# Making the basis parts of the edges inside the first edge pass instead of the node stage

**Trace summary.** The page is one execution under the profiler, slowest core; times in us unless marked ns, Lnnn a source line. Parts: engine busy times, 40 slices in busy tenths (PEclk is TensorE's granted clock), DMA queues, the critical chain, the costliest instruction groups (busy, mean ns, idle before and its releaser), DMA issues. The chain is left out here.

```text
span 11959.2 us, 193193 instructions
## 1 busy us (share of the span) xinstructions
PE 8163.0 (68%) x43972; PEld 6409.7 (54%) x43973; DVE 6864.6 (57%) x16238; ACT 5145.4 (43%) x16950; POOL 5005.9 (42%) x5222
## 2 busy tenths in 40 slices
PE   4767677777767777776677768963666666665658
PEld 3666566666656666666566658952333333333336
DVE  6555555555555555555555568872555554554448
ACT  4444444444444444444444441142554544444446
POOL 1444444444444444444444437715333344444440
PEclk7777777777777777777777778986778777777779
DMA  6222222222222222222222216652222222222224
GB/s 207 62 63 65 64 61 63 64 63 63 63 64 63 63 62 64 64 60 62 61 64 66 62 54 215 213 106 67 75 74 75 76 77 76 77 79 78 76 75 151
DMA packets 971813, 967.54 MB, mean 81 GB/s; under 512 B 452750, under 2 KB 788750, under 8 KB 971662
## 3 DMA queue, kind: packets, MB, share of 16 engines
q0 software_dynamic: 225792, 385.65, 12.4%
q1 hardware_dynamic: 512032, 346.40, 10.4%
q10 hardware_dynamic: 233936, 234.90, 5.8%
HBM read 677.57 MB, written 288.65 MB: 81 GB/s over the span
## 5 line engine op out<-in xcount | busy, mean ns | idle before, releaser
L742 POOL DMA_INDIRECT e_g_src<-table_src,e_idx x1568 | 1497.9, 955 | 3396.9 <-DVE e_msg L1002 2592.6
L781 PE MATMUL e_ps_t<-ident,e_m 128*128 128x128 f32 (+1 forms) x7840 | 1620.9, 357 | 1750.9 <-ACT e_m2t L874 1059.5
L2011 POOL DMA_INDIRECT f_e<-table,f_src x1568 | 1485.8, 948 | 2086.6 <-DVE sums L2170 994.7
L781 PEld LDWEIGHTS e_ps_t<-ident,e_m 128*128 128x128 f32 (+1 forms) x7840 | 1208.3, 181 | 1980.7 <-ACT e_m2t L874 1142.6
L742 POOL DMA_INDIRECT e_g_dst<-table_dst,e_idx x1568 | 1488.2, 949 | 477.6 <-issue 477.6
L2070 PE MATMUL f_ps_a<-sums 128*128 128x384 f32 x3936 | 1635.2, 564 | 28.8 <-issue 27.3
L2059 PE MATMUL f_ps_w<-f_w,f_hidden 64*128 64x192 f32 x3936 | 551.3, 407 | 1210.6 <-DVE sums L2170 578.5
L893 ACT ACTIVATE e_ps_v<-e_ps_v 128x128 f32<-128x128 f32 x392 | 102.7, 262 | 2517.3 <-remote 2214.4
L2070 PEld LDWEIGHTS f_ps_a<-sums 128*128 128x128 f32 x3936 | 821.1, 220 | 651.5 <-issue 345.8
L1001 DVE TENSOR_TENSOR e_mixed_v<-e_ps_v,e_y 128x384 f32<-128x384 f32 x392 | 218.4, 557 | 1614.1 <-ACT logits L895 1019.5
L2059 PEld LDWEIGHTS f_ps_w<-f_w,f_hidden 64*128 64x128 f32 x3936 | 377.3, 222 | 1313.2 <-DVE sums L2170 655.0
(11 more groups left out here) (274 smaller groups left out, 18735.5 us busy)
## 6 DMA issues: line engine op xcount, KB each, us to landing
edge_values<-e_h ACTq DMA_DIRECT2D x392, 330.0 KB
r_h<-edge_values SPq DMA_DIRECT2D x196, 660.0 KB, 4.0
sums<-sums ACTq DMA_DIRECT2D x492, 192.0 KB
e_g_src<-table_src,e_idx POOLq DMA_INDIRECT x1568
e_g_dst<-table_dst,e_idx POOLq DMA_INDIRECT x1568
f_e<-table,f_src POOLq DMA_INDIRECT x1568
f_rbf<-basis SPq DMA_DIRECT2D x492, 48.0 KB
basis<-t_part SPq DMA_DIRECT2D x42, 448.0 KB, 3.1
```

What stands on the lines that cost most here:

```text
L742: pool.indirect_dma_start(out=into[:, r, t, :], out_offset=None, in_=table, in_offset=bass.IndirectOffsetOnAxis(ap=idx[:, r, c:c + 1], axi ...
L781: last = nc.tensor.transpose(ps_t[bank][0:channels, t * P:(t + 1) * P], rows(t), ident[:])
L2011: pool.indirect_dma_start(out=rows_of_units[:, (place * RING + r) * T + t, :], out_offset=None, in_=table, in_offset=bass.IndirectOffsetOn ...
```

**Timings so far.**

- time before, median of 3 runs: 11926.64 us (11925.72 to 11932.48)
- the profiled execution: its own time, its span: 11961.07 us, 11959.2 us
- busy over the span: PE, DVE, ACT, POOL: 8163.0, 6864.6, 5145.4, 5005.9 us
- basis stores in the node stage (basis<-t_part): 42 of 448.0 KB
- granted TensorE clock of the span, mean: 0.766 of full speed

**Task.**

```python
# layer 0, per node: normalise, then two linear maps of scalars and vectors (source and destination tables)
msg_s = (s_n @ Ws_src)[src] + (s_n @ Ws_dst)[dst]
msg_v = einsum('ncx,cd->ndx', v_n, Wv_src)[src] + einsum('ncx,cd->ndx', v_n, Wv_dst)[dst]
# layer 0, per edge: radial weights of the tensor product
w1 = rbf @ W_rbf
m1_s, m1_v = _cg_tp(msg_s, msg_v, y0, y1, w1[...], ...)
# attention logits, values, softmax over destination, sum over edges; then layer 1, which uses rbf again:
h = silu(edge_scalars @ (Wfc1 / sqrt(FC_IN)))
```

**Modification.**

`prepare` now makes the parts of the first 12 groups alone (three pieces of four groups), in one go at its start. `edges` makes the parts of all other groups, one piece (four groups, 256 columns on 128 partitions) in each round of four, for use three rounds later: eight DMAs load it, ACT rounds it in three copies at the ends of groups 0, 1 and 2 of the round, DVE subtracts in groups 1 and 2, and eight DMAs store it. The loop leaves its last three rounds outside instead of its last one. Some tiles of `staircase` move into space in `logits` to make room.

```diff
+PIECE = RING * GROUP * 16 // P
+FIRST_PIECES = 3
 def prepare(...)
-    size = whole.shape[1] // chunks
+    size = FIRST_PIECES * PIECE
...
+            for at in range(lines):
+                sp.dma_start(lines_of(piece, at, bases), rbf_d[:, at * size:(at + 1) * size]).then_inc(piece_in, 16)
             sp.dma_start(gamma_s[:], row(w["gamma_s"])).then_inc(weights, 16)
...
-                wait(sp, left, (c - 2) * 2 + 1)
-                sp.dma_start(piece[:, r, :], whole[:, bass.ds(at, size)]).then_inc(piece_in[r], 16)
-                store_parts(c - 1, 1 - r, at_last)
                 store(c - 2, r)
...
             in_pairs(sp, chunks, body)
+            sp.wait_ge(rounded, 3)
+            for at in range(lines):
+                sp.dma_start(basis_of(basis_d, at * size, size), lines_of(part, at, bases)).then_inc(parts_out, 16)
...
-                    if k == LAST_PART_AT:
-                        remaining_part(c, r, 2)
-                    if not isinstance(c, int) or c < chunks - 1:
-                        if k == WHOLE_AT:
-                            whole_part(c + 1, 1 - r, j + r)
-                        if k == MIDDLE_PART_AT:
-                            remaining_part(c + 1, 1 - r, 1)
...
-                nc.vector.tensor_tensor(remain[:, r, :], piece[:, r, :], part[:, r, 0, :],
-                                        ALU.subtract).then_inc(left, 1)
...
-                nc.vector.tensor_tensor(remain[:, r, :], remain[:, r, :], part[:, r, 1, :],
-                                        ALU.subtract).then_inc(left, 1)
 def edges(...)
...
+            def load_piece(i):
...
+                wait(sp, left, i * 2 - 1)
+                for line in range(lines):
+                    sp.dma_start(lines_of(piece, line, bases),
+                                 bases_d[:, bass.ds(at + line * PIECE, PIECE)]).then_inc(piece_in, 16)
+            def store_parts(i):
...
+                sp.wait_ge(rounded, i * 3 + 3)
+                for line in range(lines):
+                    sp.dma_start(basis_of(rbf_d, at + line * PIECE, PIECE),
+                                 lines_of(parts, line, bases)).then_inc(parts_out, 16)
...
                 wait(sp, radial, u - (RING - 1))
+                if r == 0:
+                    sp.wait_ge(parts_out, (i + 1) * (lines * 16))
                 load_basis(sp, rbf[:, r, :], rbf_d, at, rbf_in[r])
+                if r == 2:
+                    load_piece(i)
+                if r == 3:
+                    store_parts(i - 1)
...
                 keep(u - 1, (r - 1) % RING, 1 - slot, i)
+                if r < 3 and piece_made(i):
+                    round_part(i, r)
+            def round_part(i, k):
+                if k == 0:
+                    act.wait_ge(piece_in, (i + 1) * (lines * 16))
+                    act.wait_ge(parts_out, (i + FIRST_PIECES) * (lines * 16))
+                else:
+                    act.wait_ge(left, i * 2 + k)
+                nc.scalar.activation(parts[:, k, :], piece[:] if k == 0 else remain[:], ACT.Copy).then_inc(rounded, 1)
...
+            def remaining(i, k):
+                dve.wait_ge(rounded, i * 3 + k + 1)
+                subtract(remain[:], piece[:] if k == 0 else remain[:], parts[:, k, :]).then_inc(left, 1)
...
                 heads_sum(x, rx, nx)
+                if r in (1, 2) and piece_made(i):
+                    remaining(i, r - 1)
                 cross_of_third(u)
```

More of the change, by code:

```diff
@@ L148, in staircase @@
     spare_i = sb("spare_i", [1, steps], I32)
-    s_f = sb("s_f", [P, steps])
     spare = sb("spare", [1, steps])
@@ L152, in staircase @@
     passed = room[:, 0:chunks * steps].rearrange("p (c s) -> p c s", c=chunks)
-    u = sb("u", [P, steps])
-    b = sb("b", [P, steps])
+    u, b, s_f = (room[:, n * steps:(n + 1) * steps] for n in range(chunks, chunks + 3))
     slot = sb("slot", [1, steps])
@@ L257, in stack_weight, with lines_of, basis_of @@
         engine.dma_start(stacked[g * n:(g + 1) * n, :], parts[:, part, :]).then_inc(sem, 16)
+def lines_of(tile, a, bases):
+    return tile[a * bases:(a + 1) * bases]
+def basis_of(basis_d, at, size):
+    return basis_d[:, bass.ds(at, size)].rearrange("(m k) n -> k m n", m=3)
 def in_pairs(engine, chunks, body):
@@ L277, in in_pairs_to_last, with prepare @@
         body(chunks - 2 + r, r, chunks // 2 - 1)
-def prepare(nc, rbf_d, basis_d, xn, table_src, table_dst, w, ident, issued):
+def prepare(nc, rbf_d, basis_d, xn, table_src, table_dst, w, ident):
     blocks = xn.shape[0] // P
@@ L285, in prepare @@
     lines = P // bases
-    whole = rbf_d.rearrange("k (a n) -> (k a) n", a=lines)
-    size = whole.shape[1] // chunks
-    assert size * chunks == whole.shape[1]
+    size = FIRST_PIECES * PIECE
     with ExitStack() as ctx:
@@ L294, in sem @@
             return ctx.enter_context(nc.semaphore(f"t_{n}"))
-        piece, remain = sb("piece", [P, 2, size]), sb("remain", [P, 2, size])
-        part = sb("part", [P, 2, 3, size], BF16)
+        piece, remain = sb("piece", [P, size]), sb("remain", [P, size])
+        part = sb("part", [P, 3, size], BF16)
         x = sb("x", [P, 2, CHUNK, D])
@@ L313, in prepare @@
         turned, multiplied, taken = sem("turned"), sem("multiplied"), sem("taken")
-        rounded, left = sem("rounded"), sem("left")
-        loaded, stored, piece_in, parts_out = ([sem(f"{n}{r}") for r in range(2)]
-                                               for n in ("loaded", "stored", "piece_in", "parts_out"))
+        rounded, left, piece_in, parts_out = sem("rounded"), sem("left"), sem("piece_in"), sem("parts_out")
+        loaded, stored = ([sem(f"{n}{r}") for r in range(2)] for n in ("loaded", "stored"))
         n_weights = 3 + 2 * 3 + 4 * 2
@@ L320, in prepare @@
         ROOT_AT = 4
-        LAST_PART_AT, WHOLE_AT, MIDDLE_PART_AT = 1, 2, 5
         xv = xn.rearrange("(c b p) f -> c p b f", b=CHUNK, p=P)
@@ L335, in lanes_of @@
             return P if k < CHUNK else (JOINTS[k - CHUNK][1] - JOINTS[k - CHUNK][0]) * CV
-        def column(engine, c):
-            return c * size if isinstance(c, int) else engine.snap(c * size)
         def copied(n):
@@ L347, in moved @@
             return n * 2 + (3 if not isinstance(n, int) or n < items - 1 else 2)
-        def parted(c):
-            return c * 3 + 1
         block = ctx.enter_context(nc.Block())
@@ L374, in store @@
                 sp.dma_start(dv[c], o[:, r, :, D:2 * D]).then_inc(stored[r], 16)
[L376 to L383, removed]
             def body(c, r, j):
-                at, at_last = column(sp, c), column(sp, c - 1)
                 wait(sp, own, (c - 1) * NORMED)
                 sp.dma_start(x[:, r], xv[c]).then_inc(loaded[r], 16)
-                wait(sp, left, (c - 2) * 2 + 1)
-                sp.dma_start(piece[:, r, :], whole[:, bass.ds(at, size)]).then_inc(piece_in[r], 16)
-                store_parts(c - 1, 1 - r, at_last)
                 store(c - 2, r)
             in_pairs(sp, chunks, body)
-            store_parts(chunks - 1, 1, column(sp, chunks - 1))
+            sp.wait_ge(rounded, 3)
+            for at in range(lines):
+                sp.dma_start(basis_of(basis_d, at * size, size), lines_of(part, at, bases)).then_inc(parts_out, 16)
             store(chunks - 2, 0)
@@ L399, in _ @@
                 sp.wait_ge(stored[r], 32 * (chunks // 2))
-                sp.wait_ge(parts_out[r], 48 * (chunks // 2))
+            sp.wait_ge(parts_out, 16 * lines)
         @block.gpsimd
@@ L408, in _ @@
         def _(act):
[L409 to L416, removed]
             def roots(c):
@@ L454, in body @@
                     move(r, k, po[slot]).then_inc(taken, 1)
-            whole_part(0, 0, 0)
+            act.wait_ge(piece_in, 16 * lines)
+            nc.scalar.activation(part[:, 0, :], piece[:], ACT.Copy).then_inc(rounded, 1)
+            act.wait_ge(left, 1)
+            nc.scalar.activation(part[:, 1, :], remain[:], ACT.Copy).then_inc(rounded, 1)
+            act.wait_ge(left, 2)
+            nc.scalar.activation(part[:, 2, :], remain[:], ACT.Copy).then_inc(rounded, 1)
             roots(0)
-            remaining_part(0, 0, 1)
             copy(0, 0, P)
@@ L490, in _ @@
         def _(dve):
+            dve.wait_ge(rounded, 1)
+            nc.vector.tensor_tensor(remain[:], piece[:], part[:, 0, :], ALU.subtract).then_inc(left, 1)
+            dve.wait_ge(rounded, 2)
+            nc.vector.tensor_tensor(remain[:], remain[:], part[:, 1, :], ALU.subtract).then_inc(left, 1)
             dve.wait_ge(weights, 16 * n_weights)
@@ L513, in body @@
                 assert d.n == SPREADS
-                dve.wait_ge(rounded, parted(c))
-                nc.vector.tensor_tensor(remain[:, r, :], piece[:, r, :], part[:, r, 0, :],
-                                        ALU.subtract).then_inc(left, 1)
                 dve.wait_ge(rooted, c + 1)
@@ L531, in body, with edges @@
                 assert d.n == NORMED
-                dve.wait_ge(rounded, c * 3 + 2)
```

(48 more changed lines are left out.)

**Outcome.** Run time went up by 11.4%.

| | before | after |
|---|---|---|
| time, median | 11920.37 us (10 runs) | 13261.37 us (9 runs) |
| ratio to before, 95% interval | | 1.1144 (1.1121 to 1.1167) |
| span of the profiled execution | 11959.2 us | 13186.8 us |
| first edge pass, first to last first message | 237.8 to 7112.1 us | 185.8 to 8357.8 us |

What follows compares the result with a forecast made beforehand. It found no single engine full in the node stage, expected TensorE to limit it afterwards, and expected edge-pass idle time to take the added work. 11926.6 - 44 (node stage) + 10 (copies) gave about 11893 us, range 11862 to 11935.

Steps and rivals of the forecast that it cites:

- The node stage loses its parts and becomes 44 us shorter: Node stage at the start: 48 us less over 14 chunks, minus about 4 us issue time for eight small loads.
- 12.9 and 9.5: Node stage: us per chunk, about 12.9 before the change and 9.5 forecast after it.
- TensorE was to become the limit: Node stage without the basis parts: TensorE, needing 8.3 us a chunk, was forecast to be the limit.
- The 8 and 6 us of VectorE and ScalarE in a chunk: Node stage without the basis parts: forecast need per chunk, some 8 us on VectorE and 6 on ScalarE.
- Three ScalarE copies a round fit, narrowly: First edge pass: copies of 0.385 us fit ahead of the m1t copies, where ScalarE idles 1.04 or 0.58 us a group.
- The 10 us of the forecast for the copies: First edge pass: likeliest loss from 285 ScalarE copies, a third of 28 us at 0.1 us each.
- VectorE's two subtractions fall ahead of a wait of over 5 us for the logits: First edge pass: two subtractions a round, near 0.4 us each, were to fit ahead of that wait.
- The sixteen small DMAs: First edge pass: a round's small transfers, in a queue running about three groups ahead, were counted as nothing.
- At the strongest, every added instruction counts in full: First edge pass: 285 copies and 190 subtractions cost 0.39 us each, 185 us, about 12068 us; slower by over 0.2%: 0.12.

**Why the prediction was wrong.**

The measured loss, 11%, has two causes, in this kernel of about the same size, and both are waits of one engine's in-order instruction stream for a rounding that ScalarE makes late. VectorE's subtractions, put in the middle of a group, wait for a rounding that stands at the end of ScalarE's preceding group, behind the logits; with that wait alone left in the kernel the time was 1.0518 of before. SyncE's store of a piece waits for the third rounding, ahead of the next indices; with that wait alone it was 1.0530. With neither, and the same instructions and transfers, it was 1.0006; with both, 1.1144.

Two limits belong to these figures. The two kernels in which VectorE does not wait leave the remainders at zero. That by itself does not bring the time down: with zeros in all three parts, and no rounding or subtracting in the pass, the clock was as before (medians 0.7645 and 0.765) and the time 1.0049. With the remainders computed and the stores one group later, the kernel took 1.0518 of before with the subtractions in the middle of the group and 1.0097 with them at its end. And SyncE's wait cost 5 to 6% only while the subtractions stood in the middle; with them at the end of the group it was 1.0212 against 1.0097 without it. Why its size depends on their place is not shown.

- *The node stage loses its parts and becomes 44 us shorter.* Right: the edge pass began at 185.8 us instead of 237.8, 52 us earlier. From the first to the last store of a chunk (44.6 to 202.6 us, then 38.1 to 152.3, thirteen chunks apart) a chunk fell from 12.2 to 8.8 us; 12.9 and 9.5 had been forecast. The way there was not quite as forecast: TensorE was to become the limit, but VectorE was busier (103 against 94 of 126 us), and TensorE's transposes waited 52.2 us for its results in the first 190 us (33.8 in the first 240 before). The 8 and 6 us of VectorE and ScalarE in a chunk were also too high: the rows before give about 7 and 4.
- *Three ScalarE copies a round fit, narrowly, into idle time of 0.58 and 1.04 us.* The fit held, though a copy took 0.44 us and not 0.385: with all five instructions in place and neither wait the time was that of before, and with the node stage's 52 us that leaves some 59 us (7 + 52) for five instructions and sixteen transfers in 95 rounds, with an interval of about 40 us either way. The clock of that kernel was 1% above that of before (0.7755 and 0.768, medians), which may hide some of it. The 10 us of the forecast for the copies are neither shown nor refuted.
- *VectorE's two subtractions fall ahead of a wait of over 5 us for the logits, so they fit.* This is the first step that failed. The room was there (the kernel with neither wait shows it), but only the 0.4 us of the instruction was laid into it, and not what the instruction itself waits for. ScalarE's order in a group is logits, two m2t copies, the copies of the heads, and only then the rounding; the trace shows it 3.9 us behind the logits. So VectorE waited past the logits (1346.7 us in the run), and what stands behind it waited too: e_cross and e_m, which make what TensorE transposes next (it stood 2.93 us for them in one group of the trace), and e_mixed_v, the first product behind the logits, 5.75 us after they began instead of 0.3. With the subtractions moved behind the products that wait for the logits, 12192 us were measured; a bare wait put back in the old place, with no work, brought that to 12986 us (one run). The Trainium skill, "PSUM — Partial Sum Buffer", section "Engine vs sequencer instructions", states that ScalarE's, VectorE's and GpSimdE's queues are strict first in, first out. The trace agrees: e_cross starts right behind the subtraction (3101.33 us, and 3100.98 plus 0.42), though another e_cross had read the same operand at 3091.88 us.
- *The sixteen small DMAs go through a queue that runs three groups ahead and cost nothing.* This is the second step that failed. The wait ahead of the eight stores holds the queue back: the third rounding comes at the end of the third group of a round, SyncE reached the store some 15 us earlier (14.8 us each, 24 times in 2000 us) and the indices behind it were late (POOL waited for them 282.2 us; 5.6 before). The transfers themselves, with no rounding in the pass, cost about 110 us, some 25 either way: a small part, but the term had been put at nothing. That is more than the 59 us above for transfers and instructions together; those two kernels store at different points of the round, and the difference is not explained.
- *At the strongest, every added instruction counts in full: 12068 us.* The time went to that side but by another way, and nine times as far (1341 against 148 us): here the sum of the durations did not bound the cost of the waits.

How SyncE's wait turns into 5% is only partly shown. In the kernels in which SyncE waits, POOL makes two gathers on end in the first group of a round, ScalarE's copies of TensorE's transposes (m1t) there come late (9.33 us idle ahead of one), and VectorE waits some 14 us for the radial weights that ScalarE scales behind them (e_ps_w). All of it goes when the stores move one group later. POOL's gather instructions still end over 50 us ahead of the message that reads their rows, so it is hardly the gathered rows that were late. That the late gathers are what holds up ScalarE's copies is not shown; no run moved the gathers alone.

The granted clock fell from 0.74 to 0.66 in the middle of the pass. It is no separate cause of VectorE's half: with that wait alone the clock was 0.73, and 5% were lost. With SyncE's wait alone it was 0.70. It was 0.70 also with SyncE's wait and the subtractions at the end of the group, where 2% were lost, so that clock alone does not make 5%; how much of SyncE's half it makes, no run tells apart. Code loading is no cause: between 355 and 8181 us, nearly the whole edge pass, the changed kernel's trace has no packet of the instruction queues.

Also open: the late place of the subtractions is not free. With no stall on SyncE it took 1.0097, and the early place without its wait 1.0006, though with remainders of zero and at a higher clock, as said.

**What to carry to other kernels.**

Before an instruction is put into another engine's idle time, write down where its inputs are made in their own engine's order, and compare that with the wait that the idle time comes from: if the input is made behind the thing the engine was waiting for, the gap is not room but becomes longer. Do the same for DMA issues: here a store that waited 14.8 us once a round held back the indices behind it in its queue. Issue it where its data has long been ready. The check for it is cheap: leave the bare wait in and take the work away, then the other way round.

**What the runs showed of the hardware.**

With the subtractions at the end of VectorE's group and SyncE still waiting, ScalarE's idle time in a group in which two gathers run on end was ended by events that the profile puts down to no instruction ("remote", 9.33 us). The transposes that its copy waits for had ended by their modelled times at 3011.8 us, and the copy came at 3024.70. In this trace the modelled end of a matmul is therefore no proof that its reader could have started; whether the transposes ended late or their signal came late, no run tells.
